# Value window of half the batches turned on chip, weights summed earlier, old rows scaled by ScalarE

## The edit

- Old content of tile 2 is scaled by `keep` on ScalarE (16 calls each for keys and values), and VectorE adds the new rows in two calls of 1,024 elements each instead of 16 of 128.
- Values of tile 0 (batches 0-15) are turned twice on TensorE: rows to columns of `vT` (16 transposes), and from there to `v2` (16 more). Only tile 1 goes through `window_v`, stored after its patch; the scatter into `window_v` is gone.
- Pool sums the weights of subjects 0 to 3 before the loop and one subject's in each of the first four pairs; the spreading comes after pair 3. Pool makes the query rope tables and rotates the second half of the queries.
- VectorE takes every second of the turned banks from turn 10 on. Pair 0's scores no longer wait for turns of key tile 1. Masks are made four pairs ahead. Some loads change queue and order.

```diff
+    turns = [("k", 2, q) ...] + [("q", 0, 0), ("q", 1, 0)] + [("k", 0, q) ...]
+    turns += [("k", 1, q) ...] + [("v", 0, q) ...] + [("q", 0, 1), ("q", 1, 1)]
+    turns += [("main", 0, q) ...]
+    by_dve = [u >= 10 and kind != "q" and q % 2 == 1 for u, (kind, tile, q) in enumerate(turns)]
 # sync
-    sp.dma_start(tab[:, 0, :], ...)
...
+    sp.dma_start(C[:, EARLY:], const[:, EARLY:])
     sp.dma_start(wT[:, :, :], ...)
-    for tile in range(2):
-        sp.wait_ge(got_vg[tile], 16)
-        sp.dma_start(window_v[P * tile:P * tile + P, :], vg[:, tile, :])
...
-    sp.wait_ge(scattered_v[0], 16)
-    load_values(0)
+    sp.wait_ge(patched_v[1], 16)
+    sp.dma_start(window_v, vg[:, 1, :]).then_inc(window_stored, 16)
     load_tails(1)
-    load_values(1)
-    sp.wait_ge(scattered_v[1], 16)
-    for k in range(2, B // CHUNK):
-        load_values(k)
-        load_tails(k)
+    sp.wait_ge(window_stored, 16)
+    for k in range(2):
+        load_values(k)
+        load_tails(2 + k)
 # gpsimd
+    rope_tables()
+    pick_weights(range(0, 2))
     pool.wait_ge(stored_k, 32)
     for tile in range(2): patch_gathered(tile, kg, scratch_k, patched_k)
+    pick_weights(range(2, 4))
     pool.wait_ge(stored_v, 32)
     for tile in range(2):
-        pool.wait_ge(window_stored[tile], 16)
+        pool.wait_ge(got_vg[tile], 16)
         patch_gathered(tile, vg, scratch_v, patched_v)
-    for tile in range(2):  # indirect store of vg[:, tile] to window_v
+    # rotation of qs[:, 4:8] with ropeA, ropeB, then q2_roped
...
     if n < NSUB // 2:
-        pick_weights(range(2 * n, 2 * n + 2))
-    elif n == NSUB // 2:
+        pick_weights(range(NSUB // 2 + n, NSUB // 2 + n + 1))
+    if n == NSUB // 2 - 1:
         for r in range(BT): spread_weights(r)
 # vector
-    for o in range(4 * k, 4 * k + 4):
-        rows = dst[0:NENT, 2, P * o:P * o + P]
-        ins = v.scalar_tensor_tensor(rows, rows, keep[:, o:o + 1], PB[0:NENT, banks[...], ...], ALU.mult, ALU.add)
+    rows = dst[0:NENT, 2, 1024 * half:1024 * half + 1024].rearrange("p (n o d) -> p n o d", n=4, o=2)
+    v.tensor_tensor(rows, rows, PB[0:NENT, banks[2 * half]:banks[2 * half] + 2, :].rearrange(...), ALU.add)
...
     if n == 0:
-        rotate_q(1)
+        take_turned(range(10, 14))
+    if n == 1:
+        take_turned(range(14, 24))
 # scalar
+    def keep_old(dst, os, kept):
+        for o in os:
+            rows = dst[0:NENT, 2, P * o:P * o + P]
+            a.activation(rows, rows, ACT.Copy, scale=keep[:, o:o + 1]).then_inc(kept, 1)
 # tensor
     if n == 0:
         turn_norms()
-        turn(12)
-        turn(13)
+        pe.wait_ge(patched_k[1], 16)
+        for u in range(10, 14): turn(u)
     if n == 1:
-        pe.wait_ge(q_roped, 2)
-        turn(14)
-        turn(15)
+        pe.wait_ge(patched_v[0], 16)
+        for u in range(14, 18): turn(u)
+        pe.wait_ge(q2_roped, 1)
+        turn(18)
+        turn(19)
+        for u in range(14, 18): pe.wait_ge(*took(u))
+        for u in range(20, 24): turn(u)
+        for u in range(20, 24): pe.wait_ge(*took(u))
```

More of the change, by code:

```diff
@@ L229, in build @@
         patched_k = [sem(f"patched_k{i}") for i in range(2)]
-        window_stored = [sem(f"window_stored{i}") for i in range(2)]
+        window_stored = sem("window_stored")
         patched_v = [sem(f"patched_v{i}") for i in range(2)]
-        scattered_v = [sem(f"scattered_v{i}") for i in range(2)]
         got_tails = [sem(f"got_tails{i}") for i in range(B // CHUNK)]
-        got_v2 = [sem(f"got_v2_{i}") for i in range(B // CHUNK)]
+        got_v2 = [sem(f"got_v2_{i}") for i in range(2)]
+        kept_k, kept_v, selected = sem("kept_k"), sem("kept_v"), sem("selected")
+        ktab_ready = sem("ktab_ready")
         zeroed, norm_done, norm_ready = sem("zeroed"), sem("norm_done"), sem("norm_ready")
@@ L260, in build, with took @@
         block = ctx.enter_context(nc.Block())
[L262 to L266, removed]
+        kv_banks, q_banks = (0, 1, 2, 4), (5, 6, 7, 4)
+        comp_k_banks, comp_v_banks = (0, 1, 2, 3), (5, 6, 0, 1)
+        turns = [("k", 2, q) for q in range(4)] + [("q", 0, 0), ("q", 1, 0)] + [("k", 0, q) for q in range(4)]
+        turns += [("k", 1, q) for q in range(4)] + [("v", 0, q) for q in range(4)] + [("q", 0, 1), ("q", 1, 1)]
+        turns += [("main", 0, q) for q in range(4)]
+        bank_of = [2, 3, 7, 4, 5, 6, 0, 1, 2, 3, 4, 5, 6, 7, 4, 5, 6, 7, 4, 5, 6, 7, 4, 5]
+        by_dve = [u >= 10 and kind != "q" and q % 2 == 1 for u, (kind, tile, q) in enumerate(turns)]
         norm_bank = 7
+        def took(u):
+            return (dve_took if by_dve[u] else act_took), by_dve[:u + 1].count(by_dve[u])
         def before(u):
@@ L278, in copy_turned @@
                 return copy(qT[:, HALF * q:HALF * q + HALF, tile, :], bank.rearrange("p (b t) -> p b t", t=T))
+            if kind == "main":
+                return copy(v2[:, 4 * q:4 * q + 4, :].rearrange("p b d -> p (b d)"), bank)
             nj, nb = (NWR, B) if tile == 2 else (BACK, HALF)
             src = bank[:, 0:4 * nj * nb].rearrange("p (o b j) -> p b j o", o=4, j=nj)
-            dst = kT[:, :, P:NPOS] if tile == 2 else kT[:, HALF * tile:HALF * tile + HALF, 0:P]
+            dst = vT[:, :, :] if kind == "v" else kT[:, :, P:NPOS] if tile == 2 else kT[:, HALF * tile:HALF * tile + HALF, 0:P]
             return copy(dst.rearrange("p b (j o) -> p b j o", o=BLOCK)[:, :, :, 4 * q:4 * q + 4], src)
@@ L287, in _ @@
             halves = (slice(0, NTILE // 2), slice(NTILE // 2, NTILE))
-            sp.dma_start(tab[:, 0, :], table[0:HALF].unsqueeze(1).broadcast_to([HALF, BACK, NBLK])).then_inc(got_tab, 16)
             for i, n in enumerate(halves):
                 sp.dma_start(xn[:, n, :], x_rows[:, n, :]).then_inc(got_x[i], 16)
+            sp.dma_start(C[:, EARLY:], const[:, EARLY:]).then_inc(got_const, 16)
             sp.dma_start(wT[:, :, :], w_qkvT.rearrange("(c p) n -> p c n", p=P)).then_inc(got_w, 16)
@@ L319, in load_values @@
                 b = slice(CHUNK * k, CHUNK * k + CHUNK)
-                sp.dma_start(v2[:, b, :], window[:, b]).then_inc(got_v2[k], 16)
+                sp.dma_start(v2[:, HALF + CHUNK * k:HALF + CHUNK * k + CHUNK, :], window[:, b]).then_inc(got_v2[k], 16)
             sp.wait_ge(stored_v, 32)
             load_tails(0)
-            sp.wait_ge(scattered_v[0], 16)
-            load_values(0)
+            sp.wait_ge(patched_v[1], 16)
+            sp.dma_start(window_v, vg[:, 1, :]).then_inc(window_stored, 16)
             load_tails(1)
-            load_values(1)
-            sp.wait_ge(scattered_v[1], 16)
-            for k in range(2, B // CHUNK):
+            sp.wait_ge(window_stored, 16)
+            for k in range(2):
                 load_values(k)
-                load_tails(k)
+                load_tails(2 + k)
             chunks = [(0, 2), (2, 4), (4, 6), (6, 7), (7, 8)]
@@ L353, in _ @@
             nc.gpsimd.tensor_tensor(held[:, :], entg[:, :], entl[:, :], ALU.mult).then_inc(held_ready, 1)
+            nc.gpsimd.tensor_scalar(cond[:, 0, :], cst("off"), c_p[:, 3:4], None, ALU.is_ge)
+            link(nc.gpsimd.tensor_scalar(cond[:, 1, :], cst("off"), c_p[:, 3:4], None, ALU.is_lt))
+            nc.gpsimd.tensor_tensor(codd[:, :, :, :], cond[:, :, :].unsqueeze(3).broadcast_to([P, 2, NTILE, 2]),
+                                    cst("odd").unsqueeze(1).unsqueeze(1).broadcast_to([P, 2, NTILE, 2]), ALU.mult).then_inc(selected, 1)
             pool.wait_ge(ids_ready, 1)
@@ L391, in _ @@
             link(nc.gpsimd.tensor_tensor(psum_i[:, :], pnone[:, :], pmax[:, :], ALU.add))
-            nc.gpsimd.tensor_scalar(patch[:, :], psum_i[:, :], -1.0, None, ALU.add)
-            for tile in range(2):
-                ins = nc.gpsimd.tensor_scalar(home[:, tile:tile + 1], pnone[:, tile:tile + 1], cst("home"), float(P * tile), ALU.add, ALU.add)
-            link(ins)
+            link(nc.gpsimd.tensor_scalar(patch[:, :], psum_i[:, :], -1.0, None, ALU.add))
             def patch_gathered(tile, dst, src, done):
@@ L402, in patch_gathered, with rope_tables @@
                     bounds_check=NENT - 1, oob_is_err=False).then_inc(done[tile], 16)
+            def rope_tables():
+                for h in range(2):
+                    a = slice(16 * h, 16 * h + 16)
+                    nc.gpsimd.tensor_tensor(ropeA[:, 0, :, a], trig[:, 1, 0, :, :], gained[:, 0, a].unsqueeze(1).broadcast_to([P, NTILE, 16]), ALU.mult)
+                    ins = nc.gpsimd.tensor_tensor(ropeB[:, 0, :, a], trig[:, 0, 0, :, :], gsin[:, 0, a].unsqueeze(1).broadcast_to([P, NTILE, 16]), ALU.mult)
+                ins.then_inc(rope_ready, 1)
+            pool.wait_ge(gains_ready, 1)
+            pool.wait_ge(trig_ready, 1)
+            rope_tables()
+            pool.wait_ge(subj_ready, 1)
+            pool.wait_ge(got_l1, 16 * 2 * BT)
+            pick_weights(range(0, 2))
             pool.wait_ge(stored_k, 32)
@@ L407, in _ @@
                 patch_gathered(tile, kg, scratch_k, patched_k)
```

(170 more changed lines are left out.)

19 lines of the change are left out of this document (8 added, 11 removed).

## The program it belongs to

```python
q, k = rope(rms(x @ Wq)), rope(rms(x @ Wk)); v = x @ Wv
k_blocks[blk, :, off] = k; v_blocks[blk, :, off] = v        # new rows written, several batches may share a block
k_all, v_all = k_blocks[block_tables], v_blocks[block_tables]
s = q . k_all * SCALE, masked to pos - 128 < kpos <= pos
x = x + (softmax(s) @ v_all) @ Wo
x = x + x @ weights[subjects] + bias[subjects]              # along T, one 32 x 32 matrix a batch
```

## Where the time went without the edit

| what | us |
|---|---|
| median of 3 runs | 130.16 (129.81 to 130.39) |
| the profiled execution, its own time | 130.61 |
| its span in the trace | 128.2 |
| busy: PE, DVE, ACT, POOL | 102.3, 79.3, 72.4, 57.8 |
| first row minimum of pair 0 starts | 55.45 |
| first transposed probabilities (pair 0) start | 62.56 |
| normalizations on the chain that ended last, two pairs apart | 97.67, 103.79, 109.91 (3.06 a pair) |
| granted clock of TensorE, 33 to 46, 46 to 56, 65 to 83, 83 to 128 | 0.89, 0.78, 0.69, 0.95 |
| DMA rate, 24 to 33 | 421 GB/s |

### One profiled run, no edit

One profiled execution on the slowest core, in us unless ns is written; L12 is line 12 of the kernel. 1 busy time (PEld: TensorE's weight loads), 2 busy tenths in 40 slices (PEclk: granted clock), 3 DMA queues, 4 the chain that ended last, 5 costly groups with the idle time before them and its releaser, 6 DMA issues.

```text
span 128.2 us, 3590 instructions
## 1 busy us (share of the span) xinstructions
PE 102.3 (80%) x1362; PEld 78.6 (61%) x1362; DVE 79.3 (62%) x309; ACT 72.4 (56%) x240; POOL 57.8 (45%) x90
## 2 busy tenths in 40 slices
PE   6978899939996069584795993299989999998961
PEld 6958798838785069464573661167656757675640
DVE  1499979899995900179076436017777777778421
ACT  0406967850139626976858565325797767677110
POOL 0027788603004723304669999704444444444400
PEclk9999999996899756999559558657999999999999
DMA  3999899999984850399996000000020002000211
GB/s 79 280 283 346 229 240 330 411 427 422 420 317 137 176 149 8 122 234 222 240 227 93 5 0 0 0 5 0 5 84 5 0 5 82 8 0 11 76 41 41
DMA packets 14000, 18.46 MB, mean 144 GB/s; under 512 B 2181, under 2 KB 12005, under 8 KB 12901
## 3 DMA queue, kind: packets, MB, share of 16 engines
q1 hardware_dynamic: 11488, 10.74, 30.4%
q0 software_dynamic: 1664, 6.78, 16.4%
q10 hardware_dynamic: 832, 0.73, 1.8%
HBM read 16.71 MB, written 6.82 MB: 183 GB/s over the span
## 4 chain that ended last, share of the span: by engine, by line
PE 34%; POOL 16%; DMA 15%; DVE 12%; ACT 11%; issue 8%; ACTq 2%; POOLq 0%; DVEq 0%
POOL xboth L436 8%; PE PB L1019 6%; DMA gain<-in_k_gain 6%; PE PB L848 6%; DMA scratch_k<-kg 5%; DMA kg<-scratch_k,patch 4%; PE PB L985 4%; ACT xboth L792 4%; PE PB L981 4%; POOL wsel L386 3%; DVE kg L563 3%; POOL wtmp L384 3%; PE PB L924 3%; PE PB L1003 2%; PE PB L1009 2%
## 5 line engine op out<-in xcount | busy, mean ns | idle before, releaser
L436 POOL TENSOR_TENSOR xboth<-xboth,rden 128x352 f32<-128x352 f32 x32 | 24.1, 772 | 30.8 <-DVE rden L648 30.6
L792 ACT ACTIVATE xboth<-masked,low 128x176 f32<-128x176 f32 x64 | 27.5, 430 | 15.0 <-DVE low L642 15.0
L655 DVE COPY xboth<-PB 128x512 f32<-128x512 f32 x16 | 11.1, 692 | 19.4 <-PE PB L985 19.4
L642 DVE CUSTOM_DVE_ANT_0 masked<-PB,mask,rqS 128x176 f32<-128x176 f32 x64 | 21.5, 393 | 0.6 <-PE PB L971 0.6
L985 PE MATMUL PB<-C,xboth 128*128 128x128 f32 x64 | 14.2, 314 | 0.0
L981 PE MATMUL PB<-C,xboth 128*128 128x128 f32 x32 | 11.3, 352 | 2.5 <-POOL xboth L436 1.2
L792 ACT ACTIVATION_READ_ACCUMULATOR xboth<-masked,low 128x1 f32 x64 | 12.0, 187 | 0.0
L924 PE MATMUL PB<-C,kg 128*128 128x128 f32 (+1 forms) x48 | 7.5, 316 | 5.5 <-DMA kg<-scratch_k,patch 5.5
L971 PE MATMUL PB<-kT,qT 32*64 32x176 f32 (+2 forms) x384 | 11.5, 309 | 0.0
L1019 PE MATMUL PB<-woT,qs 128*128 128x256 f32 x32 | 10.3, 451 | 1.2 <-ACT qs L806 1.2
L924 PEld LDWEIGHTS PB<-C,kg 128*128 128x128 f32 (+1 forms) x48 | 6.5, 169 | 6.0 <-issue 5.6
(11 more groups left out here) (170 smaller groups left out, 210.4 us busy)
## 6 DMA issues: line engine op xcount, KB each, us to landing
window_v<-vg SPq DMA_DIRECT2D x2, 1024.0 KB, 9.8
vg<-window_v SPq DMA_DIRECT2D x4, 512.0 KB, 8.6
v2t<-scratch_v SPq DMA_DIRECT2D x8, 192.0 KB, 6.3
xn<-in_x SPq DMA_DIRECT2D x2, 512.0 KB, 7.0
scratch_k<-kg SPq DMA_DIRECT2D x2, 384.0 KB, 6.2
scratch_v<-vg SPq DMA_DIRECT2D x2, 384.0 KB, 4.3
out<-xn SPq DMA_DIRECT2D x3, 256.0 KB, 2.1
wT<-in_w_qkvT SPq DMA_DIRECT2D x1, 512.0 KB, 10.2
```

The costliest lines, as they stand in the source:

```text
L436: nc.gpsimd.tensor_tensor(pr, pr, rden[:, n, 2 * j:2 * j + 2].unsqueeze(2).broadcast_to([P, 2, NPOS]), ALU.mult).then_inc(normed, 1)
L642: v.tensor_tensor_reduce(masked[:, n % 3, g, :], PB[:, g, 0:NPOS], mask[:, n, P * (g % 2):P * (g % 2) + NPOS], rqS[:, n, g:g + 1], 3e38, A ...
L655: v.tensor_copy(pT[:, n % 2, 0:512], PB[:, 4, :]).then_inc(p_main_ready, 1)
L792: a.activation(prob[:, n % 3, g // 2, SECOND * (g % 2):SECOND * (g % 2) + NPOS], masked[:, n % 3, g, :], ACT.Exp, scale=-1.0, bias=low[:, ...
```

## Forecast, written ahead of the run

The prediction took a key chain through memory, then Pool, to bound the kernel; 2 + 2.5 + 1 + 2.5 - 5 + 3.5 - 0.5 = 6 us gained gave 124.2 us, range 120.0 to 128.8 us.

## Timing with the edit

Change in run time: -4.5%.

| | before | changed |
|---|---|---|
| median, us | 130.27 (129.81 to 132.86, 4 runs) | 124.58 (123.69 to 125.94, 4 runs) |
| ratio | | 0.955 (95% interval 0.948 to 0.962) |
| the profiled execution, its own time | 130.61 | 125.94 |
| its span | 128.2 | 124.0 |
| busy PE, DVE, ACT, POOL | 102.3, 79.3, 72.4, 57.8 | 100.9, 76.9, 82.3, 63.1 |

The kernel is 5.7 us faster by the medians. The times of one kernel scatter with the granted clock from run to run (the unaltered changed kernel took 122.48 to 127.41 us in four further runs, the kernel before 125.77 to 132.72 us in fourteen, and the execution profiled for the changed kernel is the slowest of its four), so differences of under 2 us between variants are read from the traces here, not from the times alone.

A forecast was written before the change was run, and what follows sets the result against it.

The forecast's parts named there:

- Pool's new order: Loop, pairs 1 to 4: Pool from 4.49 to about 3.1 us a pair, spreading a pair sooner; about 3.5 us less.
- the front's: Ahead of the loop's first transposed probabilities: gains of 2, 2.5, 1 and 2.5 us, against a charge of 5 us.
- Merge and memory: Key chain before the loop: merge about 2 us shorter, store and gather 2.5 us off their 12.0 us.
- The first row minimum: Pair 0, after its scores: sooner by the merge's 2, the store and gather's 2.5 and the scores' 1 us.
- the pair 0 that no longer waits for the second key tile: First scores, before the loop: pair 0 starts without the second key tile, about 1 us gained.
- The rotation taken from VectorE: Before pair 1: rotating the second half of the queries leaves VectorE, giving 2.5 us.
- The value turns: Ahead of the first transposed probabilities: 32 more transposes and eight bank copies, partly hidden, charged 5 us.
- Masks in the loop: Later mask work on ScalarE gives back 0.5 us.
- The way to slower that was named: Pool's late rotation holds TensorE before the value turns; pair 2 starts 8 us later, kernel 132 us; slower had chance 0.09.

## Looking back

### Why the prediction was right, and which of its steps were not

The kernel was forecast at 124.2 us and took 124.58. The direction, the range and the total hold, and the gain comes from Pool's new order, which had a term of its own. The close hit is luck: that term was too small, the front's were too large, and they cancelled.

- **The main cause.** What made the kernel faster is Pool's summing of four subjects' weights ahead of the loop, with the spreading one pair sooner (the Pool part, below). Put alone into the kernel before, this part took it from 129.91 to 125.38 us; taken out of the changed kernel, it left 131.77 us, slower than before. In the traces the first product that needs the spread weights moves from 82.55 to 77.10 us, while the normalization of pair 1 stays at 65.0 us (76.21 and 64.14 us in a second trace of the same kernel).
- **Its size was set too small.** The prediction gave it 3.5 us; from the normalization of pair 1 to the first product with the spread weights the trace has 5.4 us, with the pace of 3.1 us a pair about as forecast. Before, three gaps of 4.49 us, a normalization of 1.50 and the spreading of 2.39 stood ahead of the first product (17.35 us with small gaps). Now it is two gaps of 3.13 and 3.07 us, a normalization, one subject's weights (1.4 us) and the spreading of 2.78 (11.95 us). The gap that fell away is worth 4.49 us and the two shorter ones 2.8 us, less 1.5 us for the subject now summed ahead of the spreading and 0.4 us for a longer spreading. How the 3.5 us were made up the prediction does not say.
- **Merge and memory.** Forecast 2 and 2.5 us off; measured 1.8 us (4.15 to 2.35 us for the merge) and 2.2 us from the merged rows to the first key turn (13.0 to 10.8 us). These were right as lengths. Missed was that the block numbers come 2.2 us later, because the first table tile is now loaded behind others on ScalarE's queue, so the first key turn comes only 1.3 us sooner (46.00 to 44.69) instead of 4.5. With that tile put back on SyncE's queue the merge started 2.25 us sooner, but only 0.6 us were left at the scores: TensorE turned the queries at 1.2 GHz in that run and needed 3.47 us in place of 1.88.
- **The first row minimum** comes 3.4 us sooner (55.45 to 52.04) where 5.5 us were forecast (2 + 2.5 + 1). The shortfall lies ahead of the first key turn; from there to the row minimum it is 7.35 us in place of 9.45, 2.1 us less, where the pair 0 that no longer waits for the second key tile was to bring 1. The prediction had read the 3.65 us of key turns as reaching up to the first scores; in the trace of the kernel before, the query turns (2.17 us), a copy and the load of the exponential's table (1.28 us) lie between. In the changed kernel TensorE still stands idle for 3.7 us before the first scores, until ScalarE has loaded that table, made two masks and copied the key banks.
- **The rotation taken from VectorE** was to give 2.5 us before pair 1. This is the step that failed. With the value turns left out, the way from the first row minimum to the first transposed probabilities took 7.6 us (51.85 to 59.49), where the kernel before took 7.1: no gain. In the kernel before, the rotation (L571) stood on the chain ahead of the exponentials of pair 1 (L792):

```profile
56.83 1.22 DVE qsw L571 x2
...
59.71 1.81 ACT xboth L792 x8
```

With it gone, the 16 transposes of the second key tile, 3.61 us at the lower clock, stand there before the scores of pair 1 (51.52 to 55.13 in the run without the value turns), and the exponentials and query copies of ScalarE behind them.
- **The value turns** were charged 5 us; leaving them out moved everything behind them 3.7 us ahead (63.21 to 59.49; 2.8 us against the second trace of the changed kernel). Together with the lost rotation they used up the whole front: the first transposed probabilities come 0.65 us later than before (0.2 us sooner in the second trace), not 3 us sooner. So the rest of the change has no gain to show for its faster front. Without the Pool part it is 1.8% slower than the kernel before; beside the Pool part it changes nothing that is clear of the scatter (125.38 us with that part alone, 124.58 and 125.83 with the whole change).
- **Masks in the loop** were charged 0.5 us. Two pairs take 6.60 us while ScalarE still makes masks, and 6.12 us after that. The chain of the changed kernel shows it by the output products of every second pair, with the last mask call on it (L769) (start us, us, what):

```profile
83.53 0.36 PE PB L1038 x16
...
90.13 0.36 PE PB L1038 x16
...
101.26 0.40 ACT mask L769
...
103.32 0.36 PE PB L1038 x16
...
109.44 0.36 PE PB L1038 x16
```

Three such stretches of 6.60 us precede the 6.12, where the chain of the kernel before has one (88.65 to 95.25, then 101.37), and so has that of the kernel with the Pool part alone (82.34 to 88.94, then 95.06): 1.0 us in place of 0.5.

So of the 5.45 us at the first product with the spread weights 4.2 us are left at the last product (124.84 to 120.68). With the Pool part alone that product starts at 118.52 us, 2.2 us sooner than in the changed kernel: 1.0 us are the masks, and 1.1 us lie between the first product with the spread weights and the stretches above, where that product took 1.19 us in the changed kernel and 0.67 us with the Pool part alone, at a granted clock of 0.81 and 0.91 from 65 to 83 us.

The way to slower that was named, TensorE waiting for Pool's late rotation in front of the value turns, did not come about: the rotation took 4.9 us where 4.5 were expected, but it ended at 52.9 us, before the value turns began at 56.00. It cost at another place: the zeroing behind it let ScalarE start its first exponentials only at 53.06, 1.02 us after the first row minimum began, where it was 0.51 us before (55.45 to 55.96). The value turns cost 3.7 us. Pool's new order in the loop gave more than both took.

### What to carry to other kernels

When several parts change at once, measure the one with the plainest arithmetic alone: here one part carried the whole gain, and the rest together gave none. Work that an engine does between the steps of a loop is on the path for as long as it makes that engine the slowest, and it is worth moving into a wait ahead of the loop (Pool waited 9.87 us there; the sums of four subjects filled about half of it and delayed what followed by 0.28 us). A gain on an early chain is worth only what is left at the next point where two engines meet; follow it by the start of one fixed instruction after another (row minimum, first transposes, first product).

### What was not expected of the hardware

**VectorE and Pool slow each other on fp32 operations with two inputs in SBUF.** The product of VectorE that rotates the first half of the queries takes 1.99 us where Pool picks weights beside it, and Pool's addition takes 1.60 us in place of 0.73. The changed kernel's timeline:

```profile
40.77 1.99 DVE L592 TENSOR_TENSOR qs<-qs,wbd 128x1024 f32<-128x1024 f32 x1
...
41.74 1.60 POOL L394 TENSOR_TENSOR wsel<-wsel,wtmp 128x256 f32<-128x256 f32 x1
...
44.12 0.73 POOL L394 TENSOR_TENSOR wsel<-wsel,wtmp 128x256 f32<-128x256 f32 x1
```

With Pool's picking of weights taken out of this stretch, the same product of VectorE:

```profile
40.87 1.23 DVE L590 TENSOR_TENSOR qs<-qs,wbd 128x1024 f32<-128x1024 f32 x1
```

So 0.76 us were lost on VectorE and 0.87 us on Pool. Pool's multiplication that also ran beside it (41.02 us) took 0.64 us, as it does alone (0.63): not every instruction beside the product is slowed. The Trainium skill, GPSIMD Engine Reference, Specifications, says that the two engines share their SBUF interfaces and contend where VectorE's instruction has two inputs in SBUF; the trace agrees, with these numbers.

**An earlier start at a lower clock.** The sixteen query turns come after 2.3 us of idle TensorE in three of the kernels. They went at 2.4 GHz throughout in the changed kernel (0.11 us each), at 1.2 GHz throughout with the two loads back on their old queues (0.21 us each), and fell from the one to the other after the first few with two mask calls moved ahead. The granted clock from 33 to 46 us was 1.00, 0.87 and 0.88. That swing of 1.6 us is as large as what either edit was to bring.

**The load of a table of functions** took ScalarE 1.28 us each time. The Trainium skill, ScalarE: Activation LUTs, What ACT_TABLE_LOAD costs, gives about 1283 ns for the load, which the trace agrees with, and about 1380 ns more for a drain, 2.66 us for every switch in all. No such drain shows here: in the changed kernel ScalarE's next instruction starts at 46.95 us, 1.29 us after the load did at 45.66, and the one before it had ended just ahead of the load; for the whole switch the measurement decides.
